# Layer 2's edge pass: edge scale on the one-hot on ScalarE, value scaling on GpSimd

## The diff under test

The scaling by the first factor goes from four ScalarE instructions to one GpSimd instruction. The product of the second factor and the edge weight goes from GpSimd to VectorE. The destination one-hot is written in bf16 with bf16 inputs (in the unused part of the room of `onehots`), and ScalarE multiplies it by the edge scale, tile by tile, into the f32 `onehot` that TensorE reads; the rows are no longer scaled by it. The matmuls keep their shapes and types.

```diff
                         def sums(b):
-                            done(pe, s_onehot, b)
-                            done(pe, s_message, b)
+                            done(pe, s_weighted, b)
+                            done(pe, s_relu, b)
 ...
                     def _(act):
-                        def scaled(b):
-                            done(act, s_fact, b)
-                            landed(act, s_far, b, 16)
-                            for g in range(TILES_PER_BATCH):
-                                last = act.activation(value_of(b)[:, g, :], value_of(b)[:, g, :],
-                                                      ACT.Copy, scale=fact[:, b.slot(RING), g, 0:1])
-                            last.then_inc(s_part, 1)
 ...
+                        def weigh(b):
+                            done(act, s_onehot, b)
+                            done(act, s_scale, b)
+                            free(act, s_sum, b, RING)
+                            for g in range(TILES_PER_BATCH):
+                                last = act.activation(onehot[:, b.slot(RING), g, :],
+                                                      plain_of(b)[:, g, :], ACT.Copy,
+                                                      scale=edge_scale[:, b.slot(RING), g:g + 1])
+                            last.then_inc(s_weighted, 1)
+                        pipeline(act, [(4, relu), (4, weigh)])
 ...
                     def _(pool):
+                        def scaled(b):
+                            done(pool, s_fact, b)
+                            landed(pool, s_far, b, 16)
+                            by = fact[:, b.slot(RING), :, 0:1].to_broadcast(
+                                [P, TILES_PER_BATCH, D])
+                            pool.tensor_tensor(value_of(b), value_of(b), by, ALU.mult)\
+                                .then_inc(s_part, 1)
 ...
-                        def weigh(b):
-                            done(pool, s_relu, b)
-                            done(pool, s_scale, b)
-                            by = edge_scale[:, b.slot(RING), :].unsqueeze(2).to_broadcast(
-                                [P, TILES_PER_BATCH, D])
-                            pool.tensor_tensor(value_of(b), value_of(b), by, ALU.mult)\
-                                .then_inc(s_message, 1)
-                        pipeline(pool, [(5, weigh), (3, scales), (3, mix)])
+                        pipeline(pool, [(3, scaled), (3, mix)])
 ...
                     def _(dve):
+                        def scales(b):
+                            done(dve, s_fact, b)
+                            free(dve, s_weighted, b, RING)
+                            dve.tensor_tensor(edge_scale[:, b.slot(RING), :],
+                                              fact[:, b.slot(RING), :, 1], tiles_of(weight, b),
+                                              ALU.mult).then_inc(s_scale, 1)
+
                         def plain(b):
-                            free(dve, s_sum, b, RING)
-                            wide = [P, TILES_PER_BATCH, P]
-                            dve.tensor_tensor(onehot[:, b.slot(RING), :, :],
-                                              iota[:, :].unsqueeze(1).to_broadcast(wide),
-                                              tiles_of(dst_rel, b).unsqueeze(2).to_broadcast(wide),
-                                              ALU.is_equal).then_inc(s_onehot, 1)
+                            free(dve, s_weighted, b, RING)
+                            wide = [P, TILES_PER_BATCH, P // 2, 2]
+                            pairs = dst_pairs[:, bass.ds(b.v * TILES_PER_BATCH, TILES_PER_BATCH), :]
+                            dve.tensor_tensor(
+                                plain_of(b).rearrange("p g (n t) -> p g n t", t=2),
+                                iota_b[:, :].rearrange("p (n t) -> p n t", t=2).unsqueeze(1)
+                                .to_broadcast(wide), pairs.unsqueeze(2).to_broadcast(wide),
+                                ALU.is_equal).then_inc(s_onehot, 1)
 ...
-                        pipeline(dve, [(2, pick), (7, add), (2, fold), (4, plain)])
+                        pipeline(dve, [(2, pick), (7, add), (2, fold), (3, plain), (2, scales)])
```

More of the change, by code:

```diff
@@ L1016, in sweep @@
                     (s_found, s_picked, s_fact, s_scale, s_part, s_mixed, s_relu,
-                     s_message, s_onehot, s_sum, s_added) = (
+                     s_onehot, s_weighted, s_sum, s_added) = (
                          ph.sem(n) for n in (
-                             "found", "picked", "fact", "scale", "part", "mixed",
-                             "relu", "message", "onehot", "summed", "added"))
+                             "found", "picked", "fact", "scale", "part", "mixed", "relu",
+                             "onehot", "weighted", "summed", "added"))
                     s_far = [ph.sem(f"far{n}") for n in range(ROW_RING)]
@@ L1026, in found_bank, with plain_of @@
                         return banks[b.slot(2)][:, 0:TILES_PER_BATCH * FACTS * NODE_TILES]
+                    def plain_of(b):
+                        at = 2 * EDGE_GROUP * HOT + b.slot(RING) * BATCH
+                        return onehots[:, :, :, :, :].rearrange("p t s g n -> p (t s g n)")[
+                            :, at:at + BATCH].rearrange("p (g n) -> p g n", n=P)
                     def sum_bank(b):
@@ L1093, in relu @@
                             act.activation(value_of(b), value_of(b), ACT.Relu).then_inc(s_relu, 1)
-                        pipeline(act, [(3, scaled), (4, relu)])
+                        def weigh(b):
[8 more added lines that the diff above has]
+                        pipeline(act, [(4, relu), (4, weigh)])
                     @block.gpsimd
                     def _(pool):
+                        def scaled(b):
[5 more added lines that the diff above has]
+                                .then_inc(s_part, 1)
                         def mix(b):
```

## The program it belongs to

```python
h = jnp.maximum(_layernorm(x, axis=-1), 0.0)
message = h[src] * (edge_weight_n2 * edge_weight)[:, None]
x = x + jax.ops.segment_sum(message, dst, num_segments=6250)
```

## Baseline

| what | value |
|---|---|
| median time | 7268.02 us |
| profiled execution, time / span | 7264.41 / 7262.6 us |
| mean granted TensorE clock over the span | 0.69 |
| layer 2's last scaling on GpSimd (L1116), first to last start | 4251.3 to 4984.5 us, 392 instructions |
| 4256 to 4980 us (724 us): busy PE / DVE / ACT / POOL | 654.05 / 717.10 / 546.74 / 715.47 us |
| same stretch: granted clock, DMA share | 0.99 to 1.00, 0.68 to 0.74 |
| load of hot_rows (L1044), issue to landing, min / median / max | 4.0 / 4.3 / 7.2 us |

### One profiled run, no edit

The page is one execution under the profiler, slowest core; times in us unless marked ns, Lnnn a source line. Parts: engine busy times, 40 slices in busy tenths (PEclk is TensorE's granted clock), DMA queues, the critical chain, the costliest instruction groups (busy, mean ns, idle before and its releaser), DMA issues. The chain is left out here.

```text
span 7262.6 us, 137491 instructions
## 1 busy us (share of the span) xinstructions
PE 4381.5 (60%) x28782; PEld 3053.2 (42%) x28978; DVE 4379.3 (60%) x20793; ACT 3045.7 (42%) x9927; POOL 5228.1 (72%) x5900
## 2 busy tenths in 40 slices
PE   2333333333357666666666659897777777777774
PEld 2333333333355332333333347775555555555542
DVE  4333333333327666666666689996566666666667
ACT  0000000000004555555555557774266666666663
POOL 4777777777736777777777769994277777777773
PEclk6555555555556767666777789997577777777776
DMA  3333333333325666666666657774333332323221
GB/s 116 103 100 103 100 104 100 104 99 104 100 49 151 170 170 170 171 169 170 170 169 170 169 160 238 234 237 156 113 80 80 79 79 79 79 79 79 80 79 46
DMA packets 657988, 909.25 MB, mean 125 GB/s; under 512 B 141822, under 2 KB 424512, under 8 KB 657537
## 3 DMA queue, kind: packets, MB, share of 16 engines
q1 hardware_dynamic: 480886, 599.15, 26.3%
q0 software_dynamic: 175648, 308.58, 18.0%
q10 hardware_dynamic: 1357, 0.47, 0.0%
HBM read 697.55 MB, written 210.23 MB: 125 GB/s over the span
## 5 line engine op out<-in xcount | busy, mean ns | idle before, releaser
L738 POOL DMA_INDIRECT rows<-src_rows,idx_slots x1568 | 1497.3, 955 | 555.2 <-issue 475.8
L738 POOL DMA_INDIRECT rows<-node_rows,idx_slots x1568 | 1500.6, 957 | 516.0 <-issue 475.7
L738 POOL DMA_INDIRECT rows<-rel_rows,idx_slots x1568 | 1482.1, 945 | 486.0 <-issue 448.6
L1161 PE MATMUL bank<-onehot,ones 128*128 128x512 f32 x1568 | 1243.2, 887 | 145.5 <-ACT onehot L1170 142.2
L1170 ACT ACTIVATE onehot<-ident,fresh_slots 128x128 f32<-128x128 f32 x3136 | 990.8, 386 | 58.6 <-DVE fresh_slots L1310 48.6
L986 DVE TENSOR_TENSOR accT<-bank,accT 96x128 f32 x392 | 112.7, 288 | 1321.2 <-PE bank L964 1321.0
L950 ACT ACTIVATE rows<-edge_in 128x128 f32<-128x128 f32 x392 | 120.5, 309 | 1834.8 <-PE bank L964 1823.4
L1262 PE MATMUL bank<-w_e,edge_in 128*128 128x256 f32 x784 | 397.0, 602 | 738.9 <-DVE onehots L817 714.8
L964 PE MATMUL bank<-onehot,rows 128*96 128x128 f32 x1568 | 390.4, 430 | 625.0 <-issue 321.4
L964 PE MATMUL bank<-onehots,rows 128*96 128x128 f32 x1568 | 393.7, 432 | 590.4 <-issue 544.8
L1262 PEld LDWEIGHTS bank<-w_e,edge_in 128*128 128x128 f32 x784 | 166.3, 263 | 1231.8 <-DVE onehots L817 793.8
(11 more groups left out here) (252 smaller groups left out, 10456.3 us busy)
## 6 DMA issues: line engine op xcount, KB each, us to landing
edge_in<-dst_line SPq DMA_DIRECT2D x392, 256.0 KB, 4.1
spill<-rows SPq DMA_DIRECT2D x392, 256.0 KB
rows<-spill SPq DMA_DIRECT2D x392, 256.0 KB, 3.0
hot_rows<-rows SPq DMA_DIRECT2D x98, 712.0 KB, 3.8
onehots<-hot_rows SPq DMA_DIRECT2D x98, 712.0 KB, 4.3
onehots<-src_low SPq DMA_DIRECT2D x98, 512.0 KB, 6.4
edge_in<-in_ea_l SPq DMA_DIRECT2D x98, 256.0 KB, 4.1
rows<-node_rows,idx_slots POOLq DMA_INDIRECT x1568
```

Of the source, the lines that this page charges most:

```text
L738: pool.indirect_dma_start(out=to[:, b.slot(ROW_RING), g, :], out_offset=None, in_=table, in_offset=bass.IndirectOffsetOnAxis(ap=idx_slots[ ...
L1161: return pe.matmul(bank, ones[:, :], diag[:, b.slot(2), :, :].rearrange("p g e -> p (g e)"), start=start, stop=True)
```

## Expected

VectorE, GpSimd and ScalarE were to fall under 1.75 us a batch, beside TensorE's 1.66; with a hot_rows stall every eight batches, 1.79 was taken. Saving 0.09 us times 392, 35 us, gave 7233 us, range 7198 to 7266 (8 in 10).

## Timing with the edit

New time over old: 1.0086, so slower.

The changed kernel takes 7333.81 us (median of 8 runs, 7331.51 to 7336.11) against 7272.11 us before (median of 8): a ratio of 1.0086 with a 95% interval of 1.0075 to 1.0097. Nearly all of it lies in layer 2's sweep: in the profiled executions its 392 folds start between 4249.6 and 5044.9 us, 795.3 us, against 4247.5 to 4980.4 us, 732.9 us, before. That is 62.4 us of the 67.0 us by which their spans differ (7329.6 and 7262.6 us); the medians differ by 61.7 us.

A forecast was written before the change was run, and what follows sets the result against it.

The forecast's parts named there:

- VectorE's sum: Layer 2's sweep: bf16 one-hot takes 0.34 us from a batch, edge scale returns 0.1 to 0.15; VectorE falls to about 1.65.
- 871 ns, the mean of that scaling: Layer 2's sweep, GpSimd: one scaling of 256 columns is swapped for another, mean 871 ns.
- The one-hot in bf16: VectorE in layer 2's sweep: 761 ns in f32 becomes 419 ns, as in layer 3's sweep.
- GpSimd's two instructions: Layer 2's sweep: the new scaling with the addition, without the small product, needs 1.4 to 1.75 us a batch.
- ScalarE's weighing and relu: Layer 2's sweep: four weighing copies at 1.28 us plus relu's 0.41 us make 1.69 us a batch.
- The load of hot_rows: TensorE's finds in layer 2's sweep: a stall of 0.8 to 1.6 us stays once in eight batches.
- The way to the other side: Layer 2's sweep: GpSimd and ScalarE wait for each other in one serial chain, 1.93 us a batch, 7288 us; slower 0.09.

## Afterwards

### Why the prediction was wrong

**The main cause.** The change put onto VectorE a tiny product with two SBUF inputs (second factor times edge weight, 128x4), right where GpSimd's new scaling of the values has just begun. The two exclude each other: the product lasted 577 ns on average instead of 146 ns, in all 198 batches of a stretch of 400 us it started inside the scaling and ended 10 to 20 ns behind it, and the mean batch of the sweep took 2.03 us instead of 1.87 (795.3 and 732.9 us by 392). It is a closed loop: the fold releases GpSimd's scaling, the scaling holds the product, and only behind the product come the pick, the addition and the next fold. With only the product moved, directly behind the fold and so ahead of GpSimd's scaling (it then works on the batch folded before), the kernel took 7259.28 us, 11 us less than the kernel before that it ran beside, where the change alone was 62 us slower; so the stall costs 72 us as the kernel stands. A one-input reduction put in the product's place, with the weight left out, took 144 ns and the kernel 7256.90 us. The Trainium skill, "SBUF — State Buffer", says in the section "Who interferes with whom" that a VectorE instruction with two SBUF inputs contends with a GpSimd instruction that reads SBUF, while a reduction on trn2 never contends, and in the section "SBUF: two separate sides" that whichever of the two starts first blocks the other to its end. The runs agree: 577 ns for the product, 144 ns for the reduction.

**The failed step** was VectorE's sum: "the edge scale on four columns gives back an estimated 0.1 to 0.15 us; VectorE falls to about 1.65 us". By itself the product has that size (146 ns), but with its waiting it took 0.50 us of VectorE, from its start to the pick's, and VectorE's round rose to 2.02 us a batch. The sum was made of busy times as if each engine ran alone. The kernel before already showed the exclusion, the other way round (its timeline):
```profile
4602.79 0.69 DVE L1145 TENSOR_TENSOR onehot<-iota,dst_rel 128x512 f32<-128x512 f32 x1
4602.89 0.65 POOL L1107 TENSOR_TENSOR edge_scale<-fact,weight 128x4 f32<-128x4 f32 x1
...
4606.60 0.20 POOL L1107 TENSOR_TENSOR edge_scale<-fact,weight 128x4 f32<-128x4 f32 x1
...
4607.34 0.68 DVE L1145 TENSOR_TENSOR onehot<-iota,dst_rel 128x512 f32<-128x512 f32 x1
...
4607.43 1.06 POOL L1116 TENSOR_TENSOR rows<-rows,edge_scale 128x256 f32<-128x256 f32 x1
```

GpSimd's product took 0.20 us clear of VectorE's f32 one-hot and 0.65 us when it started inside it. Its scaling took 602 to 615 ns in the 89 batches of 400 us where it started outside the one-hot, and 1055 to 1087 ns in the 125 where it started inside. The prediction took 871 ns, the mean of that scaling, for work; 0.45 us of each long one were waiting.

**What held.** The one-hot in bf16 fell from 761 to 407 ns (forecast 419). GpSimd's two instructions sum to 1.44 us (forecast 1.4 to 1.75), though some 0.1 us of that is waiting for VectorE's one-hot: the same scaling took 609 to 616 ns where it started beside the pick, with the product back on GpSimd, and 718 here. ScalarE's weighing and relu came to 1.28 and 0.42 us (forecast 1.69 together).

**The load of hot_rows** was forecast to keep a wait once in eight batches, for its issue hangs on the sums, and so to hold the gain down to 1.76 to 1.86 us a batch. With the stall out, this is what happened: with the product directly behind the fold a batch took 1.83 us and TensorE waited 34.5 us in 400 for the load. With the load also issued about two batches earlier, the kernel took 7185.39 us, 78 us less than the kernel before, and the finds ran at TensorE's own 1.66 us; the prediction had 7194 us, at ScalarE's 1.69 us, for a kernel without that wait. The same early issue with the product left where the change put it gave 7325.75 us, still 63 us over the kernel before: there the load wasn't the limit. So what the product's stall costs depends on what else waits: 72 us with the late load, 140 us (7325.75 against 7185.39) with the early one.

**The way to the other side** that was named, GpSimd and ScalarE waiting for each other in one chain, with 7288 us, was the wrong mechanism. The chain stayed whole when the one-input reduction stood in for the product, and the loss was gone. With GpSimd's scaling left out, which takes 0.7 us from that chain, the kernel got slower still (7365.94 us), because GpSimd's longer addition then stood where the scaling had been and held VectorE's product for 686 ns. The range ended at 7266 us and had no place for the stall.

### What to carry to other kernels

Before work moves between VectorE and GpSimd, sort VectorE's instructions by how many of their inputs lie in SBUF, and see where GpSimd runs beside those with two: even a product of four columns then cost the rest of GpSimd's instruction. Order decided more than load here: put such small products directly behind the instruction that releases GpSimd, before GpSimd's own can start. An instruction far too long for its shape, or with a wide spread between its shortest and its median, can be waiting inside its busy time; busy 99% of a stretch didn't mean work.

### What the runs showed of the hardware

- Time blocked by the other engine counts as busy on VectorE and on GpSimd, with no idle time before it and no releaser named. VectorE's product took 577 ns instead of 146 (686 with GpSimd's scaling left out), each ending 10 to 21 ns behind GpSimd's instruction; GpSimd's product 0.65 us instead of 0.20 in the kernel before.
- A VectorE product with one PSUM and one SBUF input (the pick) wasn't lengthened: in the changed kernel it ran beside GpSimd's addition in every batch and took 555 to 562 ns, and over all kernels, in the same 400 us, 552 to 576 ns.
- Less work on GpSimd made the kernel slower: 7365.94 us without its scaling, 34 us more than the changed kernel when each is held against its own runs of the kernel before. GpSimd then idled 245.1 us in 400.
